# Deformable stage: the modulation's spread set between the last two sample rounds, the weighing split four taps and five

**Profiler page.** One profiled execution on the slowest core, in us unless ns is written; L12 is line 12 of the kernel. 1 busy time (PEld: TensorE's weight loads), 2 busy tenths in 40 slices (PEclk: granted clock), 3 DMA queues, 4 the chain that ended last, 5 costly groups with the idle time before them and its releaser, 6 DMA issues. The chain is left out here.

```text
span 3253.9 us, 86811 instructions
## 1 busy us (share of the span) xinstructions
PE 2535.6 (78%) x38693; PEld 1524.4 (47%) x38693; DVE 2033.3 (62%) x2903; ACT 1766.8 (54%) x1863; POOL 1152.9 (35%) x804
## 2 busy tenths in 40 slices
PE   1775894657999907599999917499997195999998
PEld 0675332215777702155555512177775032555555
DVE  5996565835555457367777666355554663777775
ACT  1111454754555538367667747355554483777765
POOL 0221000005555316544444310155552184444442
PEclk7877897778999958799999968799998596999999
DMA  2455733120111181222222250101112621222221
GB/s 63 117 155 127 120 52 154 54 27 19 35 25 31 26 316 31 51 77 83 83 84 88 75 215 8 29 22 32 29 29 87 247 50 50 84 87 81 83 83 62
DMA packets 244230, 257.77 MB, mean 79 GB/s; under 512 B 79572, under 2 KB 174344, under 8 KB 243848
## 3 DMA queue, kind: packets, MB, share of 16 engines
q1 hardware_dynamic: 234632, 218.58, 24.7%
q0 software_dynamic: 9216, 33.56, 2.5%
HBM read 153.52 MB, written 98.57 MB: 77 GB/s over the span
## 5 line engine op out<-in xcount | busy, mean ns | idle before, releaser
L2191 PE MATMUL dense_spread<-dense_cp,kept_spread_yx 32*128 32x512 f32 x2432 | 479.2, 665 | 67.1 <-DVE dense_cp L2350 59.8
L1461 ACT ACTIVATE snake_samp<-snake_s 128x1024 f32<-128x1024 f32 x320 | 321.2, 1023 | 299.6 <-PE snake_s L1391 299.2
L2370 DVE TENSOR_TENSOR dense_hat<-dense_spread,dense_hat 128x1024 f32<-128x1024 f32 x256 | 301.6, 1220 | 248.5 <-PE dense_spread L2191 248.5
L1524 DVE TENSOR_SCALAR snake_hat<-snake_spread 128x1024 f32<-128x1024 f32 x256 | 301.5, 1219 | 205.0 <-PE snake_spread L1369 205.0
L2295 ACT ACTIVATE dense_hat<-dense_spread 128x1024 f32<-128x1024 f32 x256 | 248.8, 1022 | 284.0 <-PE dense_spread L2191 277.9
L1391 PE MATMUL snake_s<-snake_hat,snake_xt 64*64 64x128 f32 x10240 | 337.6, 274 | 19.2 <-ACT snake_samp L1461 18.8
L2315 ACT ACTIVATE dense_samp<-dense_s 128x864 f32<-128x864 f32 (+1 forms) x384 | 299.2, 834 | 78.7 <-PE dense_s L2241 78.5
L2241 PEld LDWEIGHTS dense_s<-dense_hat,dense_xt 64*64 64x64 f32 x11264 | 267.9, 134 | 145.4 <-issue 95.5
L1391 PEld LDWEIGHTS snake_s<-snake_hat,snake_xt 64*64 64x64 f32 x10240 | 285.0, 133 | 85.8 <-issue 42.2
L657 PE MATMUL dcnoff_acc<-dcnoff_low,kept_w_off 128*64 128x512 f32 x384 | 174.8, 610 | 182.4 <-DVE dcnoff_high L647 178.4
L2241 PE MATMUL dense_s<-dense_hat,dense_xt 64*64 64x108 f32 x11264 | 308.9, 257 | 0.5
(11 more groups left out here) (325 smaller groups left out, 4809.0 us busy)
## 6 DMA issues: line engine op xcount, KB each, us to landing
dense_cp<-offs SPq DMA_DIRECT2D x576, 56.0 KB
x<-blur_x SPq DMA_DIRECT2D x16, 1024.0 KB, 5.1
pre<-snake_ob SPq DMA_DIRECT2D x32, 512.0 KB, 3.8
dense_xr<-x SPq DMA_DIRECT2D x64, 256.0 KB, 3.2
out<-dense_xr SPq DMA_DIRECT2D x64, 256.0 KB, 2.6
gateconv_low<-x SPq DMA_DIRECT2D x24, 512.0 KB, 9.3
dense_cp<-offs SPq DMA_DIRECT2D x256, 48.0 KB
offs<-dcnoff_cm SPq DMA_DIRECT2D x64, 144.0 KB
```

What stands on the lines that cost most here:

```text
L1461: act.activation(samp[u % 2][:, :, i * MS:(i + 1) * MS, :, :].rearrange("p b m t h -> p b (m t h)"), sample_at(u, i)[:, :, :], ACT.Copy).t ...
L1524: ins = dve.tensor_scalar(strided(hat[u % 2][:, 0:1], GUARD + (4 * tau + 2 * half) * SW * SR, [[8, 2], [SW * SR, 2], [SR, SW], [1, 8]]), s ...
L2191: return pe.matmul(bank[:, :], k.spread_yx[r, kind, :], cp[u % 2][r, tile, :], start=True, stop=True)
L2370: dve.tensor_tensor(h, p_hat[pair][:, :, :].rearrange("p t (r x) -> p (t r) x", x=W), h, ALU.mult).then_inc(main_ready, 1)
```

**Old kernel.**

| what | value |
|---|---|
| median of 3 runs | 3254.23 us (3253.47 to 3257.26) |
| profiled execution | 3256.03 us, span 3253.9 us |
| TensorE matmul busy, whole span | 2535.6 us (78%) |
| first stage, 1363.80 to 1870.00: PE / DVE / ACT busy | 501.55 / 363.36 / 345.16 us of 506.20, clock 0.97 |
| 16 bands, 2916.84 to 3168.18: PE / DVE / ACT busy | 251.34 / 185.36 / 175.65 us of 251.34, clock 1.00 |
| start of the weighing, two bands running | 2932.55 and 2948.26: 15.71 us for a band |
| VectorE's products on a band's first four x spreads | 2936.10 to 2938.46 |
| ScalarE's copies of sample rounds 2 and 3 | 2943.32, together 1.67 us |

**Task.**

```python
offsets = conv2d(x, offset_w, offset_b)
mod = jax.nn.sigmoid(conv2d(x, mod_w, mod_b))
...
sampled = (1.0 - wy1f) * ((1.0 - wx1f) * g00 + wx1f * g01) + wy1f * ((1.0 - wx1f) * g10 + wx1f * g11)
sampled = sampled.reshape(B, C, K2, Ho * Wo)
wk = weight.reshape(O, C, K2)
out = jnp.einsum('bckp,ock->bop', sampled, wk).reshape(B, O, Ho, Wo)
out = out * mod.mean(axis=1, keepdims=True) + bias[None, :, None, None]
...
x = x + _L3_conv_ref(_gn(x), L3_conv_weight, ...)
```

**Change tried.** The modulation's spread and ScalarE's copy of it become items of their own and move behind sample round 4 (TensorE) and behind the copy of round 4 (ScalarE). The first x spreads of the next band stand after four taps of the weighing, not five. Work and buffers are the same.

```diff
@@ TensorE
                 pe.wait_ge(main_ready, 4 * u + 3)
                 spread(p_hat[0][:, 1, :], u, 1, 3, 1)
                 spread(p_hat[0][:, 0, :], u, 0, 3, 0).then_inc(last_spread, 1)
+
+            def spread_mod(u):
+
                 pe.wait_ge(main_ready, 4 * u + 4)
                 spread(p_hat[1][:, 0, :], u, 2, 3, 3).then_inc(mod_spread, 1)
...
             spread_last(0)
+            spread_mod(0)
             for u in range(NB4):
                 more = u + 1 < NB4
                 if more:
                     spread_y(u + 1, 0)
                 if u > 0:
-                    weigh(u - 1, range(0, 5))
+                    weigh(u - 1, range(0, 4))
                 if more:
                     spread_x(u + 1, 0)
                 if u > 0:
-                    weigh(u - 1, range(5, K2))
+                    weigh(u - 1, range(4, K2))
...
                 if more:
                     spread_last(u + 1)
                 sample(u, 4)
+                if more:
+                    spread_mod(u + 1)
                 sample(u, 5)
@@ ScalarE
             def keep_last(u):
                 act.wait_ge(last_spread, u + 1)
                 act.activation(hat[u % 2][:, K2 - 1, :, 0:W], ..., ACT.Copy).then_inc(last_kept, 1)
+
+            def keep_mod(u):
                 act.wait_ge(mod_spread, u + 1)
...
             keep_last(0)
+            keep_mod(0)
...
                 if more:
                     keep_last(u + 1)
-                for i in range(4, SG):
-                    copy_samples(u, i)
+                copy_samples(u, 4)
+                if more:
+                    keep_mod(u + 1)
+                copy_samples(u, 5)
```

**Outcome.** New time over old: 1.0071, so slower.

| | median us | lowest to highest | ratio to before, 95% interval |
|---|---|---|---|
| before | 3255.56 (4 runs) | 3253.47 to 3257.26 | |
| after | 3278.37 (4 runs) | 3276.48 to 3281.35 | 1.0071 (1.0058 to 1.0084) |

The change makes the kernel 0.7% slower, 22.8 us. The profiled execution after took 3278.6 us, with a span of 3276.6.

What follows compares the result with a forecast made beforehand. TensorE was taken to bound the kernel; the split and the modulation's move together were to save 0.5 to 0.65 us a band, over some 62 steady bands 31 to 40 us of 3254.23, giving 3220 us, range 3206 to 3240.

Steps and rivals of the forecast that it cites:

- That TensorE bounds the stage: TensorE is in the chain of waits all through a band of 15.71 us, and two of its groups hold waits.
- The price of a spread: In TensorE's groups: four spreads take 1.07 us unheld; six records 6/8 of 1.07, 0.80, so 1.12 of 1.92 are a wait.
- The modulation's move as a gain of 0.1 to 0.3 us a band: Moved behind round 4, the modulation's spread spares TensorE the 1.12 us wait; much comes back, leaving 0.1 to 0.3 a band.
- a wait of 0.4 at this place: TensorE waits about 0.4 us at the next band's first y spread, whose bank the last tap's product holds until 2946.41.
- ScalarE's last three copies behind one another: ScalarE's copies of round 4, modulation and round 5 take about 2.0 us from 2945.9; weighing starts at 2947.9 to 2948.2.
- The split takes away the 0.56 ahead of sampling: Starting the first x spreads a tap earlier removes nearly all of TensorE's 0.56 us wait in the four spreads before sampling.
- the split's 0.49: The split of four taps starts the first x spreads one tap of the weighing earlier, 2.45/5 = 0.49 us.
- Adding the two parts: The split and the modulation's move together yield 0.5 to 0.65 us a band, 31 to 40 us over some 62 bands.
- The way to the other side: ScalarE's later modulation copy holds the next band's second y pair: 0.2 us a band lost, about 3267 us; slower: 0.05.

**Why the prediction was wrong.**

The forecast was 3220 us (3206 to 3240) and a clear gain; the measured time is 3278.37 against 3255.56 before. The main cause of the loss is the move of the modulation's spread. Behind the last tap's spreads it ran partly beside them, and both took 1.92 us; set alone between two sample rounds it takes its full 1.05 us, and the last tap's still take 1.06. So the move frees no time and adds 0.19 us of spreads, 0.16 for the sample rounds that it cuts in two, and 0.21 where the next band's y spreads come to wait for its later copy. With the modulation alone moved, and the weighing left at five and four taps, the kernel took 3287.45 against 3256.76 us before.

**That TensorE bounds the stage.** Right: it is busy in all 251.34 us of 16 bands before and in all 240.00 us from 2900 to 3140 after.

**The price of a spread: the step that failed.** The prediction took four spreads in 1.07 us as 0.27 each and held 1.12 of the 1.92 us of the last-tap-and-modulation group for a wait that the move would remove. But spreads on different groups of 32 partitions run side by side, so a group's time divided by its count is not what one costs: with a second spread on another 32 partitions beside the modulation's, two took 1.06 us for one's 1.05 and the kernel stayed at the changed kernel's ratio (3280.60 us, 1.0071); with it on the same 32 partitions they took 1.91 and the kernel 3333.34 us. The Trainium skill's page "TensorE: Matmul & The Clock Gate", section "The mechanism", says that tiles on different row groups overlap, and these runs agree. Its section "Measured speedup vs the span model" gives 3.07 times for four with 32 rows; an estimate from these runs is near it, 4 x 0.85 / 1.07 = 3.2 times, with 0.85 us as what a spread adds where it can't overlap. So the shortest group of spreads on different partitions is about 1.07 us whatever its number up to four, the wait in the 1.92 was at most 1.92 - 1.07 = 0.85, and the part of the modulation's spread that ran beside the last tap's was free. The timeline of before shows that part:

```profile
2943.92 1.13 PE L2191 MATMUL dense_spread<-dense_cp,kept_spread_yx 32*128 32x512 f32 x4
...
2944.80 1.12 PE L2191 MATMUL dense_spread<-dense_cp,kept_spread_yx 32*128 32x512 f32 x2
```

The modulation starts at 2944.80, right behind the product that frees its bank (2944.75), while the last tap's spreads run to 2945.05. They share 0.25 us. The rows of before already held the price: from 2944.75, when the bank is free, to the group's end at 2945.91 lie 1.16 us for the one spread left, not 0.27. With the move the two are 1.06 and 1.05 in a row, 0.19 more than 1.92, and no wait is left to gain.

**The modulation's move as a gain of 0.1 to 0.3 us a band.** Wrong in sign: alone it costs 0.50 us a band (16.21 for 15.71). Beside the 0.19 stand 0.16 for cutting the last sample rounds in two. In all these kernels the sample groups of 64, 48, 32 and 16 matmuls take 1.64, 1.27, 0.90 and 0.53 us, which is 0.023 a matmul and a fixed 0.16 a group. The Trainium skill's page "TensorEngine Tiling (Array Packing)", section "Key Properties", says that changing the tiling mode drains the engine; a fixed 0.16 for each sample group (64 x 64) that stands between spreads (32 rows) agrees, though no run isolated it. A further 0.21 are in the next y spreads (1.28 for 1.07). Before, all four start together (2947.12); after the change two start at 2931.07 and the second pair only at 2931.3, right behind ScalarE's copy of the modulation (2930.65 to 2931.25), whose bank it needs. The trace shows that wait; no run tested it alone. The prediction's sum had a wait of 0.4 at this place, but for the first pair and the last tap's product, which is done at 2930.03 and holds nothing, and set it against a gain of 1.12 that wasn't there. ScalarE's last three copies behind one another were sized well (2.0 us forecast, 2.11 measured, from 2929.63 to 2931.74) but hold nothing either: the weighing starts at 2932.43, behind TensorE's own y spreads. Weighing and x spreads gave 0.07 back.

**The split takes away the 0.56 ahead of sampling.** The size was about right and the place was not. The split alone gives 0.45 us a band and 27.9 us in all (3228.85 us). Of the 0.56, 0.53 went there (1.63 to 1.10), but 0.41 came back at the next x spreads (1.07 to 1.48), which wait for ScalarE's copies of the y spreads. The products came earlier against TensorE all the same, and that paid at the last group: 1.51 instead of 1.92, since the modulation's bank was free 0.35 us into the group (2941.44 against 2941.09) instead of 0.76 (2944.75 against 2943.99). The prediction counted the split's 0.49 and the wait in that group as two separate gains.

**Adding the two parts.** The prediction gave each part a gain and added them, to 0.5 to 0.65 us a band; its own terms, 0.49 and 0.1 to 0.3, come to 0.59 to 0.79, and it gave no reason for the lower figure. But the parts don't add. Alone they give -27.9 and +30.7 us, together +22.8. The split earns most of its time by shortening the wait inside the group of last tap and modulation; where the modulation has been moved away there is no such wait, and the split then takes only 16.21 - 16.09 = 0.12 us off a band. Seen from the kernel with the split alone the move costs 16.09 - 15.26 = 0.83 us a band: 2.10 - 1.51 = 0.59 in the spreads, 0.16 in the sample rounds, 0.21 in the y spreads, less 0.13 in the weighing with its x spreads (5.40 for 5.53).

**The way to the other side.** The prediction's strongest way to a loss was that ScalarE's late copy of the modulation holds the second y pair, with a loss of 0.2 us a band, 3267 us. The wait exists at that size (0.21 us a band), but it is only one part of the 0.56 that the move adds there, beside 0.19 of spreads and 0.16 of sample rounds that the prediction had at nothing. A chance of 0.05 for a loss was too little beside a gain that rested on one division.

**What to carry to other kernels.**

Read what a small matmul costs from a group of its own size, not from a larger group divided by its count: matmuls on different groups of 32 partitions run together, so one alone can cost what four cost, and a matmul that starts late beside others may be half free. Before moving work out of a group to spare it a wait, take the group's shortest length (1.07 us here) from its present one: that is the most there is to gain. Against it stand the item's full length at the new place (1.05) and what it costs to cut the group there in two (0.16). Two changes that cut the same wait don't add.

**What the runs showed of the hardware that wasn't expected.**

VectorE's last operation of a band (mod, bias and x into `xr`, both tensors in SBUF) takes 2.48 us in the timeline of before, where it starts together with a GpSimd subtraction of 1.93 us:

```profile
2939.11 1.93 POOL L2165 TENSOR_TENSOR dense_rows<-xn 128x816 f32<-128x816 f32 x1
2939.11 2.48 DVE L2384 SCALAR_TENSOR_TENSOR dense_xr<-dense_mod,kept_par,dense_xr 128x512 f32<-128x512 f32 x1
```

With only the weighing's split changed, it starts 0.25 us ahead of GpSimd's small copy and takes 0.85, and the copy takes 0.87 instead of the 0.41 it has before. VectorE and GpSimd in the timeline of that kernel:

```profile
2936.04 0.85 DVE L2384 SCALAR_TENSOR_TENSOR dense_xr<-dense_mod,kept_par,dense_xr 128x512 f32<-128x512 f32 x1
```

```profile
2933.81 2.53 POOL L2179 TENSOR_TENSOR dense_xt<-dense_xt,kept_of_pair 128x1408 f32<-128x1408 f32 x1
2936.29 0.87 POOL L2164 COPY dense_rows<-xn 128x272 f32<-128x272 f32 x1
```

The Trainium skill's page "SBUF — State Buffer", section "Who interferes with whom", has VectorE and GpSimd share one pair of ports under an exclusive lock, for which a VectorE instruction with two SBUF inputs contends with a GpSimd instruction that reads SBUF. The timelines agree in part: before, VectorE's operation ends 0.55 us behind GpSimd's, and with the split alone GpSimd's copy ends 0.27 behind VectorE's. But there VectorE's operation also starts 0.30 us before GpSimd's multiplication ends (2936.04 against 2936.34) and takes only 0.85, and no run here shows why; GpSimd's spans in a profile are rough. In the kernel with the split alone the time saved isn't on the path: VectorE then idles 2.19 us for TensorE's x spreads.
